# A state-space scan: h turned into tokens by channels and weighed there, on one core

### What is the reference?

```python
dt = softplus(dt_in @ dt_proj_w.T + dt_proj_b)
dA = exp(dt[..., None] * A)                     # A = -exp(A_log)
dBx = dt[..., None] * B[:, :, None, :] * x[..., None]
def step(h, inp):                               # along the 512 tokens
    h = dA_t * h + dBx_t
    y = einsum('bdn,bn->bd', h, C_t)
    return h, y
y = y + D * x
x = layernorm(x + y)
```

### Which lines change?

Two of each four 128-token tiles of h (tiles 0 and 1) are turned by TensorE into one PSUM bank, and VectorE multiplies each by C (one value per partition now) and adds it to the output tile in SBUF. The other two (tiles 2 and 3) are turned into a second bank, ScalarE multiplies them by C into SBUF, and TensorE adds them up in PSUM. GpSimd has no product with C any more. da has three PSUM banks instead of two. The scan's output lies in SBUF with tokens on the partitions, and the normalisation reads it there. C is no longer stored in DRAM and spread from there.

```diff
-        AT_LO, BOTH = slice(3 * GAP, 3 * GAP + STATE), slice(2 * GAP, 4 * GAP)
-        RING = 4
+        RING, DAS = 4, 3
         STEPS = BATCH * STATE
         LAST = KC - 1
-        SUMMED = (7, 8, 10, 11)
-        DIRECT = (6, 9, 12, 13)
+        HALF = PER_BLOCK // 2
+        SUMMED = (7, 9, 11, 13)
...
-        mag = g.X[:, 0:2 * KC, :].rearrange("p (s c) t -> p s c t", s=2)
-        pos = g.X[:, 2 * KC:4 * KC, :].rearrange("p (s c) t -> p s c t", s=2)
+        mag, pos = (sb(n, [P, 2, KC, NB]) for n in ("mag", "pos"))
         bbc = sb("bbc", [P, RING, NB])
-        cbs = sb("cbs", [P, RING, NB])
         dbx = sb("dbx", [P, 2, KC, NB])
         h = sb("h", [P, 2, KC, NB])
-        hc = sb("hc", [P, 2, NB])
-        hp = sb("hp", [P, 2, NB])
-        da = ps("da", [P, 2, NB])
-        cbc = ps("cbc", [P, NB])
+        hw = sb("hw", [P, 2, DIM])
+        da = ps("da", [P, DAS, NB])
         aux = ps("aux", [P, NB])
+
         y = ps("y", [P, KC, NB])
...
-            def weigh_last(n):
-                nc.gpsimd.tensor_tensor(hp[:, n % 2, :], cbs[:, n % RING, :], h[:, n % 2, LAST, :],
-                                        ALU.mult).then_inc(hp_ready, 1)
...
+            def copy_c(b):
+                act.wait_ge(c_turned, b + 1)
+                turned = aux[:, 0:PER_BLOCK * ROWS].rearrange("p (t r) -> p t r", r=ROWS)
+                nc.scalar.activation(cT[:, b], turned[:, :, AT_C], ACT.Copy).then_inc(c_ready, 1)
...
+            def decay(i):
+                n, c = i // KC, i % KC
+                b = n // STATE
+                if i >= DAS:
+
+                    act.wait_ge(h_ready, i - DAS + 1)
...
+            def weigh_high(n, j):
+
+                b, q = n // STATE, HALF * n + j
+                act.wait_ge(high_turned, q + 1)
+                if n % STATE == 0:
+                    act.wait_ge(c_ready, b + 1)
+                if q >= 2:
+
+                    act.wait_ge(hw_added, q - 1)
+                nc.scalar.activation(hw[:, q % 2, :], y[:, 1, :], ACT.Copy,
+                                     scale=cT[:, b, HALF + j, n % STATE:n % STATE + 1]).then_inc(hw_ready, 1)
+
+            def copy_base(b, j):
+
+                act.wait_ge(base_ready, HALF * b + j + 1)
+                nc.scalar.activation(g.X[:, PER_BLOCK * b + j, :], y[:, 1, :], ACT.Copy).then_inc(base_copied, 1)
+
+            def finished(b, j):
+                act.wait_ge(hw_added, HALF * (STATE * (b + 1) - 1) + j + 1)
+                nc.scalar.activation(g.X[:, PER_BLOCK * b + HALF + j, :], y[:, HALF + j, :], ACT.Copy).then_inc(high_read, 1)
...
+            decay(0)
+            decay(1)
+            for n in range(STEPS + 1):
+                if n < STEPS:
+                    decay(KC * n + 2)
+                    beside(n, 0)
+                    decay(KC * n + 3)
+                if n:
+                    weigh_high(n - 1, 0)
+                if n + 1 < STEPS:
+                    decay(KC * n + 4)
+                if n:
+                    weigh_high(n - 1, 1)
+                if n < STEPS:
+                    beside(n, 1)
+                if n + 1 < STEPS:
+                    decay(KC * n + 5)
+                if n < STEPS:
+                    beside(n, 2)
+            for j in range(HALF):
+                finished(BATCH - 1, j)
...
-            def weigh(n, c):
-                k = by_dve(n) + c
-                dve.wait_ge(h_ready, KC * n + c + 1)
-                dve.wait_ge(c_ready, n + 1)
-                if k >= 2:
-
-                    dve.wait_ge(y_own, k - 1)
-                nc.vector.tensor_tensor(hc[:, k % 2, :], cbc[:], h[:, n % 2, c, :], ALU.mult).then_inc(hc_ready, 1)
+            def weigh_low(n, j):
+
+                b, k = n // STATE, HALF * n + j
+                dve.wait_ge(low_turned, k + 1)
+                if n % STATE == 0:
+                    dve.wait_ge(c_ready, b + 1)
+                    dve.wait_ge(base_copied, HALF * b + j + 1)
+                else:
+
+                    dve.wait_ge(weighed, k - 1)
+                acc = g.X[:, PER_BLOCK * b + j, :]
+                nc.vector.scalar_tensor_tensor(out=acc, in0=y[:, 0, :], scalar=cT[:, b, j, n % STATE:n % STATE + 1], in1=acc,
+                                               op0=ALU.mult, op1=ALU.add).then_inc(weighed, 1)
...
+                    nc.vector.tensor_tensor_scan(h[:, n % 2, c, :], da[:, i % DAS, :], dbx[:, n % 2, c, :], 0.0,
                                                  ALU.mult, ALU.add).then_inc(h_ready, 1)
-                    if c:
-                        weigh(n, c - 1)
-                    if n == 0 and c == 0:
-                        split_c(1)
-                    if m == 2 and c == 1 and b + 2 < BATCH:
-                        split_c(b + 2)
-            for c in range(2):
-
-                dve.wait_ge(y_own, by_dve(STEPS - 1) + c + 1)
-                dve.wait_ge(u_ready, made(BATCH - 1, LAST))
-                nc.vector.tensor_copy(g.XT[:, c, (BATCH - 1) * NB:BATCH * NB], y[:, c, :]).then_inc(y_read, 1)
+                    if n and c in (1, 2):
+                        weigh_low(n - 1, c - 1)
+            for j in range(HALF):
+                weigh_low(STEPS - 1, j)
...
+            def scaled_tile(out, b, t, alone):
+
+                if b == 0:
                     pe.wait_ge(skip_ready, KC)
-                pe.matmul(y[:, c, :], skip[:, c, :], g.XT[:, c, b * NB:(b + 1) * NB], start=False, stop=False)
-
-            def gather(n, c):
+                at = b * NB + t * P
+                for c in range(KC):
+                    mm = pe.matmul(out[:, c * P:(c + 1) * P], g.XT[:, c, at:at + P], skip[:, c, :], start=alone, stop=alone)
...
+            def base(b, j):
+
+                if b:
+                    pe.wait_ge(hw_ready, HALF * (STATE * b - 2 + j))
+                scaled_tile(y[:, 1, :] if b else da[:, 1 + j, :], b, j, True).then_inc(base_ready, 1)
...
+            def turn(n, t):
+                low, j = t < HALF, t % HALF
+                k = HALF * n + j
+                if j == 0:
+                    pe.wait_ge(h_ready, KC * (n + 1))
+                if n == 0 and j == 0:
+
+                    pe.wait_ge(mag_ready, KC + 1 + (not low))
+                    pe.wait_ge(pos_ready, 1 + (not low))
+                elif low:
+                    pe.wait_ge(weighed, k)
+                else:
+                    pe.wait_ge(hw_ready, k)
+                if not low and j == 0 and n + HALF < STEPS and n % STATE >= STATE - HALF:
+
+                    pe.wait_ge(base_copied, HALF * (n // STATE + 1) + n % STATE - (STATE - HALF) + 1)
+                for c in range(KC):
+                    mm = pe.transpose(y[:, 0 if low else 1, c * P:(c + 1) * P], h[:, n % 2, c, t * P:(t + 1) * P], g.ident[:])
+                mm.then_inc(low_turned if low else high_turned, 1)
+
+            def gather(n, j):
                 b, m = n // STATE, n % STATE
+                k = HALF * n + j
                 if m == 0:
 
                     if b:
-                        pe.wait_ge(y_read, KC * (b - 1) + c + 1)
+                        pe.wait_ge(high_read, HALF * (b - 1) + j + 1)
                     else:
-                        pe.wait_ge(mag_ready, KC + c + 1)
-                        pe.wait_ge(pos_ready, made(1, c))
-                if c == LAST:
-                    pe.wait_ge(hp_ready, n + 1)
-                    pe.matmul(y[:, c, :], g.ident[:], hp[:, n % 2, :], start=(m == 0),
-                              stop=(m == STATE - 1)).then_inc(y_pool, 1)
-                else:
-                    k = by_dve(n) + c
-                    pe.wait_ge(hc_ready, k + 1)
-                    pe.matmul(y[:, c, :], g.ident[:], hc[:, k % 2, :], start=(m == 0),
-                              stop=(m == STATE - 1)).then_inc(y_own, 1)
+                        pe.wait_ge(mag_ready, KC + HALF + j + 1)
+                        pe.wait_ge(pos_ready, HALF + j + 1)
+                pe.wait_ge(hw_ready, k + 1)
+                pe.matmul(y[:, HALF + j, :], g.ident[:], hw[:, k % 2, :], start=(m == 0),
+                          stop=(m == STATE - 1)).then_inc(hw_added, 1)
+
+            def beside(n, place):
+
+                b, m = n // STATE, n % STATE
+                if b + 2 < BATCH:
+                    if m < 2:
+                        project_rows(b + 2, 2 * m + place)
+                    if 2 <= m < 2 + KC and place:
+                        project_z(b + 2, m - 2)
+                if m == 6:
+                    scaled_tile(y[:, HALF + place, :], b, HALF + place, False)
+                if b + 1 < BATCH:
+                    if m in SUMMED:
+                        (sum_dt_last if place else sum_dt_first)(b + 1, SUMMED.index(m))
+                    if m == STATE - 1 and place == 0:
+                        turn_c(b + 1)
+                    if m >= STATE - 2 and place:
+                        base(b + 1, m - (STATE - 2))
...
+            for n in range(STEPS + 1):
+                if n:
+                    turn(n - 1, 0)
```

(231 more changed lines are left out.)

54 lines of the change are left out of this document (10 added, 44 removed).

### What does the profiler show before the change?

The page is one execution under the profiler, slowest core; times in us unless marked ns, Lnnn a source line. Parts: engine busy times, 40 slices in busy tenths (PEclk is TensorE's granted clock), DMA queues, the critical chain, the costliest instruction groups (busy, mean ns, idle before and its releaser), DMA issues. The chain is left out here.

```text
span 1850.4 us, 24181 instructions
## 1 busy us (share of the span) xinstructions
PE 1711.7 (93%) x7666; PEld 1055.7 (57%) x7666; DVE 1458.4 (79%) x2715; ACT 817.3 (44%) x1415; POOL 681.4 (37%) x419
## 2 busy tenths in 40 slices
PE   8988979777899995999899999999999999999997
PEld 2333324223677774876434333335778888888885
DVE  7999999999866666754699999884976776776677
ACT  7657474444413554321577777775521111111113
POOL 5998999996264554400001030001031131231000
PEclk8999999999998997999999999999999999999999
DMA  5434344331059998764533433310000000000002
GB/s 163 124 120 121 120 129 119 105 82 53 8 198 341 414 414 289 262 231 162 160 120 110 121 99 99 99 54 36 1 35 1 35 35 1 35 35 1 1 1 91
DMA packets 117471, 213.80 MB, mean 116 GB/s; under 512 B 20163, under 2 KB 42051, under 8 KB 116569
## 3 DMA queue, kind: packets, MB, share of 16 engines
q1 hardware_dynamic: 112225, 195.47, 31.6%
q0 software_dynamic: 5120, 16.78, 2.8%
HBM read 148.94 MB, written 63.24 MB: 115 GB/s over the span
## 5 line engine op out<-in xcount | busy, mean ns | idle before, releaser
L2228 DVE TENSOR_REDUCE early_top<-att_first 128x1 f32<-128x512 f32 x480 | 303.3, 683 | 35.8 <-PE att_first L2107 35.7
L562 DVE TENSOR_TENSOR_SCAN ssm_h<-ssm_da,ssm_dbx 128x512 f32<-128x512 f32 x256 | 303.8, 1206 | 1.8 <-ACT ssm_da L441 1.5
L283 POOL TENSOR_TENSOR ssm_dbx<-ssm_u,ssm_bbc 128x2048 f32<-128x2048 f32 x63 | 285.5, 4532 | 26.0 <-DVE ssm_h L562 25.4
L2189 ACT ACTIVATE att_prob<-att_second 128x1024 f32<-128x1024 f32 x256 | 248.0, 1023 | 88.7 <-PE att_second L2128 87.1
L653 PE MATMUL ssm_y<-ssm_hc,all_ident 128*128 128x512 f32 x384 | 214.4, 641 | 42.2 <-DVE ssm_hc L528 42.2
L441 ACT ACTIVATE ssm_da<-ssm_dt,ssm_minus_a 128x512 f32<-128x512 f32 x256 | 176.7, 691 | 167.6 <-DVE ssm_h L562 167.3
L2628 ACT ACTIVATE ffn_hh<-ffn_bank 128x256 fp32r<-128x256 f32 x112 | 43.1, 385 | 407.6 <-PE ffn_bank L2585 407.6
L127 PE MATMUL ffn_bank<-pairs_wh,last_XH 128*128 128x512 f32 x448 | 175.7, 392 | 0.2 <-DVE ffn_h L2652 0.2
L128 PE MATMUL ffn_bank<-pairs_wl,last_XH 128*128 128x512 f32 x448 | 175.7, 392 | 0.0
L129 PE MATMUL ffn_bank<-pairs_wh,last_XL 128*128 128x512 f32 x448 | 174.8, 390 | 0.0
L2336 POOL TENSOR_TENSOR pairs_raw<-pairs_raw,pairs_scales 128x512 f32<-128x512 f32 x42 | 42.2, 1040 | 314.1 <-DMA pairs_raw<-in_w 314.1
(11 more groups left out here) (359 smaller groups left out, 3737.9 us busy)
## 6 DMA issues: line engine op xcount, KB each, us to landing
all_X<-in_w SPq DMA_DIRECT2D x29, 769.0 KB, 11.3
ssm_bbc<-brow_dram SPq DMA_DIRECT2D x64, 256.0 KB, 4.1
ssm_cbs<-crow_dram SPq DMA_DIRECT2D x64, 256.0 KB, 3.4
sorted_x<-ssm_zero SPq DMA_DIRECT2D x47, 256.0 KB, 3.6
sorted_y<-exp_y SPq DMA_DIRECT2D x47, 256.0 KB, 11.5
mlps_raw<-in_w SPq DMA_DIRECT2D x14, 769.0 KB, 9.3
pairs_raw<-in_w SPq DMA_DIRECT2D x6, 1536.0 KB, 6.3
v_dram<-all_sums SPq DMA_DIRECT2D x16, 512.0 KB
```

The source lines that it names most:

```text
L283: nc.gpsimd.tensor_tensor(dbx[:, n % 2], u[:, n // STATE % 2], bbc[:, n % RING, :].unsqueeze(1).to_broadcast([P, KC, NB]), ALU.mult).then_ ...
L562: nc.vector.tensor_tensor_scan(h[:, n % 2, c, :], da[:, i % 2, :], dbx[:, n % 2, c, :], 0.0, ALU.mult, ALU.add).then_inc(h_ready, 1)
L2189: nc.scalar.activation(prob[step % 2][:, js, :], p_second[second_place(step, pair) % 2][:], ACT.Exp, scale=DK ** -0.5).then_inc(exp_done, 1)
L2228: nc.vector.tensor_reduce(top[w % 2][:, qt, item:item + 1], p_first[first_place(m) % FIRSTS][:], AX.X, ALU.max).then_inc(max_done, 1)
```

### How fast was the old version?

| | before |
|---|---|
| device time, median of 3 runs (lowest to highest) | 1853.79 us (1851.02 to 1854.56) |
| span of the profiled execution | 1850.4 us |
| first to last scan of VectorE | 28.7 to 440.1 us |
| VectorE busy, 60 to 166 us / 274 to 381 us | 103.5 of 106 us / 105.1 of 107 us |
| ScalarE busy, 60 to 166 us | 66.5 of 106 us |
| GpSimd busy, 60 to 166 us | 98.6 of 106 us |
| TensorE busy, and its granted clock, 60 to 166 us | 94.8 of 106 us, 1.00 |
| GpSimd: dbx of a step / product with C / product for u | 4.53 / 1.28 / 1.30 us |
| VectorE: centring of a 128x512 tile from PSUM (L850) | 0.78 us |
| VectorE: tensor_scalar, 128x512, SBUF to SBUF (L494) | 0.43 us |

### What was predicted before the run?

The prediction took a chain through ScalarE and TensorE, 6.4 us per step against 6.25, to bound the scan. Its terms, +10, +8, -7, +1.5 and -5.5, sum to +7: 1860 us, range 1828 to 1886.

### What happened to the run time?

Change in run time: +1.0%.

The changed kernel takes 1872.1 us (median of 4 runs, 1866.95 to 1875.58) against 1852.5 us before on the same chips: 1.010 times as long, 95% interval 1.0076 to 1.0124. It is slower by 19.6 us. The prediction had 1860 us, range 1828 to 1886, with 0.56 on slower.

A forecast was written before the change was run, and what follows sets the result against it.

The forecast's parts named there:

- +7 us: Whole kernel: the sum of all the predicted gains and losses, giving 1860 us.
- VectorE alone would need 5.86 us per step: Scan: four scans at 1.13 us and two fused weigh-and-add operations at 0.67 take 5.86 us per step, if nothing else is late.
- A chain through the fourth decay, the weighing of tile 2, the turn of tile 3, the product of tile 2 and the turn of tile 1 sets the period, at 6.4 us; +10 us: Scan: VectorE's last scan waits for this chain, 6.4 us per step against 6.25, 64 x 0.15 = +10 us.
- Steps with more work and a lower granted clock add 8 us: Scan: two more products before tile 3's turn, ScalarE also making dt, and a clock somewhat under full add about 8 us.
- GpSimd no longer breaks VectorE's rhythm: -7 us: Scan: GpSimd loses one 1.27 us product per step, so steps where it also scales x stop breaking the rhythm: -7 us.
- The tail behind the last scan: +1.5 us: After the last scan: the tail has the same chain as a step, +1.5 us.
- The normalisation saves 16 x 0.35 = 5.5 us: Normalisation, limited by VectorE: centring took 0.78 us from PSUM, a like operation 0.43 on SBUF; 16 x 0.35 = -5.5 us.
- The other side: about 1818 us: Scan: if turned tile 1 is ready in time, each step costs VectorE's own 5.86 us; chance of faster 0.34.

### Why was the prediction right, and where a term was off?

The main cause of the measured +19.6 us is one chain per step through ScalarE and TensorE, longer than VectorE's own work, and made longer still in the ten steps in which TensorE, after waiting, runs at half clock. At full clock VectorE waited 0.49 us per step and the period was 6.37 us, against 6.25 before. With TensorE turning tile 1 ahead of adding tile 2's product, and nothing else changed, the period was 5.77 us and the kernel took 1832.8 us. The forecast of 1860 us had the direction and the mechanism. Its +7 us is about a third of the measured +19.6, and the wide range, 1828 to 1886, took up the rest: some terms were too small and others too large, and they partly cancelled.

- *VectorE alone would need 5.86 us per step.* Right: 5.77 to 5.80 us where nothing was late.
- *A chain through the fourth decay, the weighing of tile 2, the turn of tile 3, the product of tile 2 and the turn of tile 1 sets the period, at 6.4 us; +10 us.* Right in its links and near in size: 6.37 us, (6.37 - 6.25) x 64 = +7.7. Either of two links, moved by itself, took the wait away in undisturbed steps: TensorE turning tile 1 ahead of adding tile 2's product (1832.8 us), and ScalarE weighing tile 2 ahead of the fourth decay (1839.0 us).
- *Steps with more work and a lower granted clock add 8 us.* The kind was right and the size too small: this is the term that was mis-sized. The whole excess over 64 x 6.37 us was 20.2 us, and 14.8 of it came from ten periods in which TensorE was at half clock. I took the clock as a small average loss. But the clock hardly fell between the kernels (0.97 before and 0.96 after, from 60 to 440 us); what changed is the slack. Before, six steps had a mean granted clock of 0.73 and still took 6.25 us each, without a wait of VectorE. After, half clock about doubles the distance from one of TensorE's links to the next (0.50 to 0.91 us from the turn of tile 3 to tile 2's product, 0.85 to 1.71 from there to the turn of tile 1) in a chain without slack, which costs some 1.4 us each time. With idle products put into the last batch the clock there rose from 0.92 to 1.00 and the long waits were gone. The Trainium skill, "TensorE: Matmul & The Clock Gate", section "What's actually happening", says that the throttled state is the default and activity releases it; the traces agree, as the clock fell to 0.50 in steps in which TensorE had waited, and stayed at 1.00 where idle products filled its waits.
- *GpSimd no longer breaks VectorE's rhythm: -7 us.* Right in sign, too small, and the reason was wrong. The scan before exceeded 64 x 6.25 us by 11.4 us, and all of this went but the 1.8 us of the first period, which is long in both kernels. But no wait of VectorE in it was for GpSimd: 5.0 us of its waits, seven of 0.3 to 0.9, were ahead of weighings, where TensorE spread C late behind its sums for dt. In the kernel before (the sum, the spread, the weighing that waits):

```profile
213.54 1.02 PE L614 MATMUL ssm_aux<-ssm_u,all_ident 128*128 128x512 f32 x2
...
214.49 0.50 PE L630 MATMUL ssm_cbc<-ssm_c_parts,ssm_sel 64*128 64x512 f32 x1
...
215.08 0.69 DVE L528 TENSOR_TENSOR ssm_hc<-ssm_cbc,ssm_h 128x512 f32<-128x512 f32 x1 [0.79 <-DVE ssm_h L562]
```

  The profile names VectorE's own scan for that wait, but this scan had ended 0.79 us before; the spread ended last. About 2 us more were three instructions of 0.69 us in which VectorE split C for later batches, which the changed kernel has no more.
- *The tail behind the last scan: +1.5 us.* Measured +1.3.
- *The normalisation saves 16 x 0.35 = 5.5 us.* Wrong: the stage became 1.3 us shorter, but not by the centrings, which took 12.7 us together instead of 12.5; from the start of the first to the end of the last it took 32.4 us, 31.3 before, and what got shorter lies around them. A centring from SBUF to SBUF took 0.52 us where it ran free, against 0.78 from PSUM, but those that met a GpSimd instruction were held until it ended, two of them took 2.2 us, and the mean was 0.79. The Trainium skill, "SBUF — State Buffer", section "Who interferes with whom", has VectorE's tensor_scalar among the operations that can take the port pair shared with GpSimd, and says that whichever issues first holds it for its whole instruction. The traces agree, by the ends that lie 0.27 to 0.29 us apart, whether GpSimd ran a tensor_tensor, a tensor_scalar or a memset. Read ahead of time, that rule would have put the term in doubt.
- Not foreseen: +1.4 us ahead of the first scan, where VectorE copies two base tiles out of PSUM (1.28 us).
- *The other side: about 1818 us, if the turned tile 1 is ready when its turn comes.* With TensorE turning it ahead of tile 2's product VectorE's second weighing waited no more in about half of the steps, and little in the others, and the kernel took 1832.8 us. The period was even a little shorter than forecast, but the scan stayed 19.7 us above 64 x 5.77: the first period is long in every kernel (some 8 us), and in steps with work beside the chain VectorE still waited.

By these numbers the scan's 16.5 us are 7.7 (base period) + 20.2 (excess after) - 11.4 (excess before). What the runs leave open is which steps the half clock falls on, and why the later stages, in code that no kernel changed, took 1362 to 1369 us in one profile or another; most of the difference lies in the attention stage.

### What carries over to other kernels?

Taking work off the busiest engine pays only if what it waits for arrives in time: write down, for one period, the chain through the other engines in the order of their queues, and add it up next to the busy time. An in-order queue makes a link of whatever stands ahead of the urgent instruction; here swapping two calls was worth 39 us, turning a change that lost 1% into one that gains 1.2%. A TensorE that waits much in such a chain also risks half clock, which lengthens just the chain that made it wait.

### What did the runs show of the hardware?

- TensorE's granted clock stood at 0.50 for 3.2 us right behind a stretch in which it was busy for 1.24 of 3.60 us and idle for at most 1.35 us at a time; a like stretch one step on, 1.25 of 3.60, was followed by 1.00. At 0.50 four transposes of 128x128 took 1.12 us instead of 0.66, and a float32 product of 512 columns 1.92 instead of 1.02. With unused products in the waits the clock was 1.00 for 89 us.
- VectorE's tensor_scalar from SBUF to SBUF, 128x512 float32, takes 0.52 us alone, and ends 0.27 to 0.29 us behind the GpSimd instruction that it meets: tensor_tensor, tensor_scalar or memset. Started 0.08 us ahead of GpSimd's tensor_tensor, it took 0.52, and the tensor_tensor 3.75 us instead of 3.48. From PSUM it took 0.78 us, with the same GpSimd work beside it. The scan and the fused weighing, which each read one operand from PSUM and one from SBUF, kept 1.21 and 0.74 us beside a GpSimd that was busy for 72% of the time.
